# Conv-LSTM, state-space mixer and experts on eight cores: recurrence waits reordered, chunk steps of TensorE grouped by array shape

## The chip, the cores and the metric

The kernel runs on the 8 cores of one Trainium2 chip, each on 8 of the 64 images, with no exchange between cores. The metric is device microseconds of the slowest core. Before the change three runs gave a median of 718.0 us (717.88 to 719.28).

## What is computed

The input is x (64, 64, 32, 32). Three layers follow one another, each added to its input:

```
h, c = h0, c0                      # skewed image, 63 diagonals of up to 32 rows
for diagonal: gates = W1 h + W0 shift(h) + Wi x + b ; i, g, f, o = split(gates)
              h_new = c * sigmoid(o) ; c_new = sigmoid(f) * c + sigmoid(i) * tanh(g)
x += unskew(h)
tokens: x += mamba(LN(x), fwd) + reverse(mamba(reverse(LN(x)), bwd))   # 4 heads of 32, state 32
        y_chunk = (C B^T * exp(segsum)) (x dt) + C state * exp(cumsum) ; state = state * decay + B^T (x dt decay)
x += sum of the top 2 of 8 experts, weighted by the router
```

Each core takes a pair of 128-token-wide streams at a time: two images times two directions, called streams q = 0 to 3 (q // 2 is the direction e, q % 2 the image b).

## The kernel before, in words

**Recurrence** (about 38 to 146 us). A Python loop over n = 0 to 62 writes out every diagonal on each engine. TensorE (lines 427 to 446) fills the PSUM banks of diagonal n, which alternate with n's parity: bank 0/1 holds gate o, 2/4 gate f, 3/5 gates i and g. It first adds the biases (8 bf16 products), then the image (8 fp32), then the two taps of h (16 fp32), o and i ahead of f and g. All are 64x64 tiles of the array, and an fp32 product is two records in the trace. Its first product waits for c_ready of diagonal n-2, its h products for h_ready of n-1. ScalarE takes sigmoid of o (L785), sigmoid of f and i (L788), tanh of g (L789). VectorE makes h (L1056), f*c (L1059), i*g in two halves (L1064) and the new c (L1067). From n = 36 on it also does one setup operation behind each diagonal.

A wait written ahead of an instruction is either carried by it or stands as an instruction of its own in the queue. Of several waits the first one written is carried. h writes gate_done, gate_mm, c_ready, resid_done in that order; the new c writes c_part, then h_ready.

**Pairs.** Four image pairs follow (`pairs`, L103): front(0), chunks(0), then for each later pair its front, with the late part (norm, router, experts) of the pair before laid between its steps by the table SCHED, and its chunks, in which the next pair's start is laid (BEHIND). A front is a list of 40 fills: a fill is one PSUM bank, written by TensorE (`fill`, L493), read by ScalarE (`fill`, L825) or VectorE; four banks rotate, and fill j waits until fill j-4 is read. Fills 0 to 3 are B and C, 4 to 11 x, 12 to 19 z (one fp32 product of 128x128 with 512 columns each, whose weights are zero in one half of the rows), 20 to 27 the decays (a bf16 product with U), then transposes. ScalarE writes U for all four streams (L851, 4 of 128x1024) behind its fill 8. Before fill 10 it waits for the late part's centred norm (L794).

**Chunk steps.** `chunks` runs k = 0 to 7, for four streams. On TensorE, in this order (L721 to 752):

- `decays` of k+1 (L672 128x128 with 512 columns, bf16, and for each stream two masks of 128x64, L674); waits for the exponentials of k,
- `outputs` of direction 0: for each stream 4 products within the chunk (L697, 128x32 tiles) and 4 carried from the state (L702, 32x32 tiles),
- `states` of direction 0 (L712, 128x32 tiles), `outputs` of direction 1,
- `scores` of k+1, direction 0 (L685, 32x128 tiles, bank 4), `states` of direction 1, `scores` of direction 1, which waits for direction 0.

ScalarE takes the exponential of each decay bank (L962), VectorE multiplies it by the scores (L1290), and after the chunk's products adds the skip (L1298) and updates the state (L1307, or L1305 at k = 0). `outputs` and `states` of k+1 write the banks that these read, so TensorE waits for y_skip and st_done. The next pair's transposes and norm are laid in by quarters 4k+q.

Of the kernel before, what the change touches and what calls it, by code (L numbers as in the profile page):

```python
# [7 lines left out]
BF16 = mybir.dt.bfloat16  # L8
ALU = mybir.AluOpType
# [107 lines left out]
def build(nc, d, out):  # L117
    with ExitStack() as ctx:
# [13 lines left out]
        cols, acol, ones_di = sb("cols", [P, C_END]), sb("acol", [P, 1]), sb("ones_di", [P, C])  # L132
        biasrow, ones_bf = sb("biasrow", [P, 2 * NE], BF16), sb("ones_bf", [P, Q], BF16)
# [55 lines left out]
        U = carve(NST * T // 2).bitcast(BF16).rearrange("p (q t) -> p q t", q=NST)  # L189
# [66 lines left out]
        u_done = signal("u_done", NST)  # L256
# [9 lines left out]
        y_mm, st_mm, st_done = signal("y_mm", NST * NCH), signal("st_mm", 2 * NCH), signal("st_done", NST * NCH)  # L266
# [27 lines left out]
        SETUP = 16  # L294
# [111 lines left out]
        def _(pe):  # L406
# [21 lines left out]
            for n in range(DIAGS):  # L428
# [4 lines left out]
                if n >= 2:  # L433
                    pe.wait_ge(c_ready, n - 1)
# [58 lines left out]
            def fill(t, j):  # L493
                what, b, u, e = fills[j]
                if j >= FB:
                    await_(pe, read_by[j - FB][0], t, read_by[j - FB][1])
# [15 lines left out]
                elif what == "z":  # L512
                    ins = mm(o, wz[:, e, :], xs[:, c0 + e:c0 + e + HALF], start=True, stop=True)  # L513
                elif what == "e":
                    await_(pe, u_done, t, 2 * e + b + 1)
                    ins = mm(o, sele[:, 2 * e + b, :], U[:, 2 * e + b, us], start=True, stop=True)
# [148 lines left out]
            def decays(t, k):  # L665
# [4 lines left out]
                for q in range(NST):  # L670
                    c = chunk(q, k)
                    mm(ps[:, q, :], U[:, q, Q * c:Q * c + Q], V[:, c, :, :], start=True, stop=False, skip_group_check=True)  # L672
# [5 lines left out]
            def scores(t, k, e):  # L678

                c, p0 = chunk(2 * e, k), 64 * e  # L680
                if e:
                    await_(pe, g_half, t, k + 1)
                for b in range(2):
# [5 lines left out]
            def outputs(t, k, e):  # L689

                c, bank = chunk(2 * e, k), 6 + e
                for q in (2 * e, 2 * e + 1):
                    ys = slice(Q * (q % 2), Q * (q % 2) + Q)
                    await_(pe, m_done, t, NST * k + q + 1)
                    for h in range(HEADS):
                        hs = slice(32 * h, 32 * h + 32)
# [24 lines left out]
            def chunks(t, before, behind):  # L721
# [805 lines left out]
```

## Time and profile before

| | us |
|---|---|
| three runs, median (lowest to highest) | 718.0 (717.88 to 719.28) |
| the profiled execution | 719.08 |
| its span on the slowest core (core 4) | 717.0 |
| spans of the eight cores | 711.0 to 717.0 |
| PE busy / PEld / DVE / ACT / POOL | 602.4 / 329.9 / 457.5 / 335.9 / 189.6 |
| recurrence | 38 to 146 |
| chunk stretches, first scores product to next stage | 211.8 to 267, 342.1 to 397.4, 471.4 to 526.7, 601.6 to 656.5 |
| fronts 2 to 4, with the late part of the pair before | 75.1, 74.0, 74.9 long |
| last late part | 656.5 to 717.0 |

PE is TensorE's matrix products, PEld its weight loads, DVE VectorE, ACT ScalarE, POOL GpSimd. A busy engine is one with an instruction in flight. "Idle before, releaser" says how long the engine stood before an instruction and whose semaphore ended that; "issue" means that the profile shows no such semaphore.

### The profile page before, as it was taken

The numbers are of one execution on the slowest core, as the hardware profiler recorded it, in microseconds if no ns is written. First come the engines' busy times: TensorE is split into PE (matmuls) and PEld (weight loads), VectorE is DVE, ScalarE is ACT, GpSimd is POOL, SyncE is SP. The second block draws the span as 40 slices with busy tenths as digits, with TensorE's granted clock in tenths as the row PEclk, the third lists the DMA queues.
The fourth block names the chain that finished last, engine by engine and source line by source line (L and its number), as shares of the span: only waits on it lengthen the run. The fifth ranks groups of instructions, "written<-read, shape, count | busy, mean of one in ns | idle before, by whom it ended". The sixth has DMA issues, their size and how long they took to land.

```text
span 716.9 us, 19755 instructions; the slowest of 8 cores (711.0 to 717.0 us)
## 1 busy us (share of the span) xinstructions
PE 602.4 (84%) x8516; PEld 329.9 (46%) x8516; DVE 457.5 (64%) x1019; ACT 335.9 (47%) x647; POOL 189.6 (26%) x255
## 2 busy tenths in 40 slices
PE   0089997738979999899999998999999899998257
PEld 0077776622455543464545344455534454553142
DVE  0758888535457665767676485776757587663544
ACT  0244444245753559660445877243578633334100
POOL 0101232100543430612533033243311523441100
PEclk9999999757999999979999998999999889999659
DMA  8100001110401000520110052010004111000021
GB/s 231 65 3 5 4 5 49 37 42 16 102 1 31 3 2 1 117 59 1 30 32 2 2 117 59 2 31 2 2 2 100 39 39 30 3 3 2 0 59 30
DMA packets 10023, 24.39 MB, mean 34 GB/s; under 512 B 2360, under 2 KB 5584, under 8 KB 8912
## 3 DMA queue, kind: packets, MB, share of 16 engines
q1 hardware_dynamic: 8400, 21.57, 12.4%
q10 hardware_dynamic: 1536, 1.55, 0.8%
q8 instruction: 67, 1.10, 0.7%
q14 instruction: 20, 0.16, 0.1%
HBM read 6.87 MB, written 3.67 MB: 15 GB/s over the span
## 4 chain that ended last, share of the span: by engine, by line
PE 63%; DVE 19%; ACT 9%; issue 5%; ACTq 2%; DMA 1%; DVEq 0%; POOLq 0%; POOL 0%
PE ps L511 6%; PE ps L697 6%; PE ps L702 5%; PE ps L672 5%; PE ps L685 5%; PE ps L424 5%; PE ps L612 4%; PE ps L513 4%; PE ps L674 4%; PE ps L531 4%; DVE sb_work L1064 3%; PE ps L596 3%; PE ps L506 3%; PE ps L712 2%; PE ps L457 2%
## 5 line engine op out<-in xcount | busy, mean ns | idle before, releaser
L962 ACT ACTIVATE sb_work<-ps 128x512 f32<-128x512 f32 x128 | 71.6, 596 | 85.2 <-PE ps L674 85.1
L424 PE MATMUL ps<-sb_work 64*64 64x4 f32 (+31 forms) x3024 | 87.3, 256 | 4.4 <-issue 4.4
L1290 DVE TENSOR_TENSOR sb_work<-sb_work,ps 128x512 f32<-128x512 f32 x128 | 79.9, 680 | 3.8 <-PE ps L685 3.8
L1400 POOL TENSOR_TENSOR sb_work<-sb_work 128x256 f32<-128x256 f32 x64 | 46.5, 726 | 130.7 <-DVE sb_work L1298 130.7
L424 PEld LDWEIGHTS ps<-sb_work 64*64 64x64 f32 x3024 | 75.2, 147 | 7.1 <-issue 4.8
L1298 DVE SCALAR_TENSOR_TENSOR sb_work<-sb_work,sb_cols,ps 128x256 f32<-128x256 f32 x64 | 30.7, 480 | 65.3 <-PE ps L712 65.3
L1349 POOL TENSOR_TENSOR sb_work<-sb_work,sb_hdelta 128x512 bf16<-128x512 f32 x32 | 37.3, 1200 | 112.0 <-DVE sb_work L1136 112.0
L1384 POOL TENSOR_TENSOR sb_work<-sb_work 128x256 f32<-128x256 f32 x64 | 45.4, 732 | 46.3 <-DVE sb_work L1169 46.3
L511 PE MATMUL ps<-sb_work,sb_wc 128*128 128x512 f32 x128 | 57.3, 597 | 0.0
L697 PE MATMUL ps<-sb_work 128*32 128x128 f32 x1024 | 52.6, 284 | 3.1 <-DVE sb_work L1290 3.1
L1239 DVE TENSOR_TENSOR sb_work<-sb_work,ps 128x512 f32<-128x512 f32 x64 | 41.1, 683 | 21.7 <-PE ps L596 21.7
L672 PE MATMUL ps<-sb_work 128*128 128x512 bf16 x128 | 49.8, 389 | 0.2
L1336 POOL TENSOR_TENSOR sb_work<-sb_work 128x4 f32<-128x4 f32 (+31 forms) x63 | 22.6, 358 | 101.9 <-DVE sb_work L1056 101.9
L702 PE MATMUL ps<-sb_work 32*32 32x128 f32 x896 | 47.8, 283 | 0.0
L685 PE MATMUL ps<-sb_work 32*128 32x128 f32 x256 | 45.2, 296 | 2.5 <-DVE sb_work L1169 2.5
L457 PE MATMUL ps<-sb_ident,sb_work 128*128 128x128 f32 x128 | 24.5, 339 | 22.6 <-DVE sb_work L1100 18.8
L836 ACT ACTIVATE sb_work<-ps,sb_cols 128x512 f32<-128x512 f32 x48 | 31.2, 683 | 16.8 <-PE ps L511 14.6
L513 PE MATMUL ps<-sb_work,sb_wz 128*128 128x512 f32 x64 | 34.2, 686 | 5.7 <-ACT sb_work L836 5.7
L685 PEld LDWEIGHTS ps<-sb_work 32*128 32x128 f32 x256 | 33.0, 185 | 12.6 <-issue 5.6
L674 PE MATMUL ps<-sb_mask,sb_ident_bf 128*64 128x256 bf16 x256 | 38.4, 297 | 0.0
L511 PEld LDWEIGHTS ps<-sb_work,sb_wc 128*128 128x128 f32 x128 | 23.4, 189 | 31.6 <-issue 30.9
L898 ACT ACTIVATE sb_work<-ps 128x512 f32<-128x512 f32 x8 | 4.8, 597 | 69.3 <-PE ps L612 69.3
(171 smaller groups left out, 1065.6 us busy)
## 6 DMA issues: line engine op xcount, KB each, us to landing
sb_work<-sb_work SPq DMA_DIRECT2D x48, 256.0 KB, 4.7
out<-sb_work SPq DMA_DIRECT2D x8, 256.0 KB, 3.2
sb_work<-t_scratch SPq DMA_DIRECT2D x3, 512.0 KB, 4.1
sb_work<-in_x SPq DMA_DIRECT2D x4, 256.0 KB, 7.7
sb_work<-in_x ACTq DMA_DIRECT2D x4, 256.0 KB, 6.5
t_scratch<-sb_work SPq DMA_DIRECT2D x1, 768.0 KB, 5.0
sb_reset<-in_reset SPq DMA_DIRECT2D x1, 512.0 KB, 7.7
sb_work<-in_share_of SPq DMA_DIRECT2D x1, 512.0 KB, 7.9
```

The source lines that it names most:

```text
L424: ins = mm(to, w, rhs[rows], start=start, stop=stop, skip_group_check=True, tile_position=(C * h, C * (h ^ GATE_AT[g][3])))
L511: ins = mm(o, wc[:, e, jj, 0:DI], xs[:, a:a + HALF], start=jj == 0, stop=jj == 1)
L513: ins = mm(o, wz[:, e, :], xs[:, c0 + e:c0 + e + HALF], start=True, stop=True)
L672: mm(ps[:, q, :], U[:, q, Q * c:Q * c + Q], V[:, c, :, :], start=True, stop=False, skip_group_check=True)
L674: ins = mm(ps[m:m + MB, q, :].rearrange("p (h t) -> p h t", h=HEADS)[:, :, m:m + MB], ident_bf[:, m:m + MB], mask[:, q // 2, :, :], start= ...
L685: ins = mm(ps[:, 4, Q * q:Q * q + Q], BCS[p0:p0 + 32, b, Q * c:Q * c + Q], C4[p0:p0 + 32, q, Q * c:Q * c + Q], start=True, stop=True, tile ...
L697: ins = mm(ps[hs, bank, ys], XDT[:, q, c, hs], LMS[k % 2][:, q, h, :], start=True, stop=k == 0, skip_group_check=True, tile_position=(0, 3 ...
L702: ins = mm(ps[hs, bank, ys], ST[hs, q, :], ED[hs, q, Q * c:Q * c + Q], start=False, stop=True, skip_group_check=True, tile_position=(32 * ...
L962: do(LMS[k % 2][:, q, :, :], ps[:, q, :].rearrange("p (h t) -> p h t", h=HEADS), ACT.Exp, bias=0.0).then_inc(exp_done.sem, 1)
L1290: tt(LM[:, q, :, :], LM[:, q, :, :], ps[:, 4, Q * q:Q * q + Q].unsqueeze(1).to_broadcast([P, HEADS, Q]), ALU.mult).then_inc(m_done.sem, 1)
L1384: tt(hv(XDEC[:, k % 2, 2 * e:2 * e + 2, :]), hv(XDT[:, 2 * e:2 * e + 2, c, :]), ZT[:, c, 2 * e:2 * e + 2, HEADS:2 * HEADS].unsqueeze(3).to ...
L1400: tt(SZ[:, qs, cs], SZ[:, qs, cs], XC[:, qs, cs], ALU.mult).then_inc(yg_done.sem, 1)
```

## The change

- Recurrence: on VectorE h writes its wait for c_ready first. On TensorE the bias and image products of o and i come first and wait for c_part of diagonal n-2 (i*g is done); those of f and g follow and wait for c_ready.
- U: one tile of 1024 columns for all four streams, written by one ScalarE instruction with scale and bias columns `ucol`, which one more setup operation sums. The decay product takes only the 32 rows of its stream (tile 32x128).
- z: each product takes only the 64 rows in which its weights are not zero (tile 64x128); the fills of e = 0 and 1 follow each other, and the first waits for both banks.
- Chunk steps: `outputs` is split into `within` and `carried`. The step is now: within (4 streams), states (4), carried (4), scores of k+2, decays of k+3. Scores wait for all of m_done of the step before. VectorE multiplies k+1 ahead of the skip and state of k. Exponentials of k+2 wait for `within` of k alone. ScalarE's laid-in work moves behind the next step's exponentials.

```diff
 for two in GATE_ORDER:
+    if n >= 2:
+        pe.wait_ge(*((c_part, 3 * (n - 1)) if two == GATE_ORDER[0] else (c_ready, n - 1)))
     for g in two:
         tiles(n, None, g, ones_bf[:, 0:N], N, g != GATE_G, False)
-for two in GATE_ORDER:
     for g in two:
         tiles(n, 0, g, XN[...], G4 * inside, False, False)
...
+if n:
+    dve.wait_ge(c_ready, n)
 dve.wait_ge(gate_done, 3 * n + 1)
 dve.wait_ge(gate_mm, 4 * n + 1)
-if n:
-    dve.wait_ge(c_ready, n)
...
-ins = mm(o, wz[:, e, :], xs[:, c0 + e:c0 + e + HALF], start=True, stop=True)
+ins = mm(o, wz[rows, e, :], xs[rows, c0 + e:c0 + e + HALF], start=True, stop=True,
+         skip_group_check=True, tile_position=(rows.start, 0))
...
-for q in range(NST):
-    do(U[:, q, :], REM, ACT.Identity, scale=col(C_UA + q), bias=col(C_UB + q))
+do(U, REM, ACT.Identity, scale=ucol[:, 0:1], bias=ucol[:, 1:2])
...
-mm(ps[:, q, :], U[:, q, Q * c:Q * c + Q], V[:, c, :, :], start=True, stop=False, ...)
+mm(ps[:, q, :], U[rows, Q * c:Q * c + Q], V[rows, c, :, :], start=True, stop=False, ...,
+   tile_position=(rows.start, 0))
...
-scores(t, 0, 0)
 decays(t, 0)
-scores(t, 0, 1)
+scores(t, 0, e)  # e = 0, 1
+decays(t, 1)
+scores(t, 1, e)
+decays(t, 2)
 for k in range(NCH):
-    if k + 1 < NCH:
-        decays(t, k + 1)
     if k:
         await_(pe, y_skip, t, 2 * k)
         await_(pe, st_done, t, NST * k)
-    await_(pe, xdec_done, t, 2 * k + 2)
-    outputs(t, k, 0)
-    begin(behind, 4 * k)
-    states(t, k, 0)
-    begin(behind, 4 * k + 1)
-    outputs(t, k, 1)
-    scores(t, k + 1, 0)
-    begin(behind, 4 * k + 2)
-    states(t, k, 1)
-    scores(t, k + 1, 1)
+    for q in range(NST):
+        within(t, k, q)
+    await_(pe, xdec_done, t, 2 * k + 2)
+    for e in range(2):
+        states(k, e)
+    begin(behind, 4 * k)
+    if k:
+        for q in range(NST):
+            carried(k, q)
+    begin(behind, 4 * k + 1)
+    if k + 2 < NCH:
+        for e in range(2):
+            scores(t, k + 2, e)
+    begin(behind, 4 * k + 2)
+    if k + 3 < NCH:
+        decays(t, k + 3)
     begin(behind, 4 * k + 3)
```

## Rows read from the trace of the kernel before

**Rows 1.** The page: granted TensorE clock in the 40 slices, in tenths
```profile
PEclk9999999757999999979999998999999889999659
```

**Rows 2.** Busy us by stretch: start:end, length, PE, PEld, DVE, ACT, POOL, PEclk
```profile
211.80:267.00 55.20, 54.42 (x916) 28.93 (x920) 39.11 (x87) 26.55 (x47) 22.99 (x32) 1.00 0.04 12
601.60:656.50 54.90, 53.29 (x896) 27.40 (x896) 34.08 (x81) 21.09 (x36) 22.98 (x32) 0.97 0.05 12
656.50:717.00 60.50, 33.87 (x174) 15.65 (x174) 26.56 (x52) 10.38 (x17) 3.92 (x3) 0.74 0.11 27
```

**Rows 3.** Timeline of two diagonals: start us, us, what, [idle before, releaser]
```profile
91.07 0.29 DVE L1067 TENSOR_TENSOR sb_work<-ps,sb_work 128x128 f32<-128x128 f32 x1
...
91.42 0.14 PEld L424 LDWEIGHTS ps<-sb_ones_bf,sb_work 64*64 64x64 bf16 x8 [0.31 <-DVE sb_work L1067]
...
91.50 1.32 PEld L424 LDWEIGHTS ps<-sb_work 64*64 64x64 f32 x48
...
91.57 0.29 DVE L1056 TENSOR_TENSOR sb_work<-sb_work,ps 128x128 f32<-128x128 f32 x1 [0.20 <-PE ps L424]
...
92.19 0.61 DVE L1064 TENSOR_TENSOR sb_work<-ps,sb_work 64x128 f32<-64x128 f32 x2
...
92.68 0.26 ACT L785 ACTIVATE ps<-ps 128x128 f32<-128x128 f32 x1 [0.67 <-PE ps L424]
...
92.83 0.29 DVE L1067 TENSOR_TENSOR sb_work<-ps,sb_work 128x128 f32<-128x128 f32 x1
...
93.17 0.37 ACT L788 ACTIVATE ps<-ps 128x256 f32<-128x256 f32 x1 [0.23 <-PE ps L424]
...
93.58 0.30 DVE L1059 TENSOR_TENSOR ps<-ps,sb_work 128x128 f32<-128x128 f32 x1
```

**Rows 4.** Timeline of VectorE on a late diagonal
```profile
105.13 0.27 DVE L1056 TENSOR_TENSOR sb_work<-sb_work,ps 128x104 f32<-128x104 f32 x1
```

**Rows 5.** Timeline of TensorE's weight loads over one chunk step
```profile
243.63 0.10 PEld L672 LDWEIGHTS ps<-sb_work 128*128 128x128 bf16 x1
...
243.96 0.11 PEld L674 LDWEIGHTS ps<-sb_mask,sb_ident_bf 128*64 128x64 bf16 x2 [0.23 <-issue]
...
244.19 0.16 PEld L697 LDWEIGHTS ps<-sb_work 128*32 128x32 f32 x8
...
244.54 0.15 PEld L702 LDWEIGHTS ps<-sb_work 32*32 32x32 f32 x8 [0.20 <-issue]
...
245.60 0.22 PEld L712 LDWEIGHTS ps<-sb_work 128*32 128x32 f32 x16 [0.20 <-issue]
...
245.72 0.17 PEld L697 LDWEIGHTS ps<-sb_work 128*32 128x32 f32 x8
...
247.14 0.52 PEld L685 LDWEIGHTS ps<-sb_work 32*128 32x128 f32 x4 [0.20 <-issue]
...
247.78 0.22 PEld L712 LDWEIGHTS ps<-sb_work 128*32 128x32 f32 x16
```

**Rows 6.** Timeline, runs of one instruction: x fills, score products, exponentials
```profile
176.42 14.01 PE L511 MATMUL ps<-sb_work,sb_wc 128*128 128x512 f32 x32
...
215.40 2.48 DVE L1290 TENSOR_TENSOR sb_work<-sb_work,ps 128x512 f32<-128x512 f32 x4 [0.96 <-PE ps L685]
...
216.08 2.25 ACT L962 ACTIVATE sb_work<-ps 128x512 f32<-128x512 f32 x4 [0.72 <-PE ps L674]
```

**Rows 7.** Timeline of the second image pair's front
```profile
293.14 4.62 ACT L851 ACTIVATE sb_work<-sb_work,sb_cols 128x1024 bf16<-128x1024 f32 x4
...
302.16 7.12 PE L513 MATMUL ps<-sb_work,sb_wz 128*128 128x512 f32 x12 [1.90 <-ACT sb_work L836]
...
302.58 1.57 ACT L836 ACTIVATE sb_work<-ps 128x512 f32<-128x512 f32 x3
...
306.18 1.22 DVE L1100 SCALAR_TENSOR_TENSOR sb_work<-sb_work 128x1024 f32<-128x1024 f32 x1 [3.40 <-POOL sb_work L1357]
...
309.33 1.04 PE L457 MATMUL ps<-sb_ident,sb_work 128*128 128x128 f32 x8
```

More of the change, by code:

```diff
@@ L494, in fill @@
                 what, b, u, e = fills[j]
-                if j >= FB:
-                    await_(pe, read_by[j - FB][0], t, read_by[j - FB][1])
+                if j >= FB and (what != "z" or e == 0):
+                    ahead = j - FB + (what == "z")
+                    await_(pe, read_by[ahead][0], t, read_by[ahead][1])
                 o, bank = ps[:, j % FB, :], j % FB
@@ L670, in decays @@
                 for q in range(NST):
-                    c = chunk(q, k)
-                    mm(ps[:, q, :], U[:, q, Q * c:Q * c + Q], V[:, c, :, :], start=True, stop=False, skip_group_check=True)
+                    c, rows = chunk(q, k), stream(q)
+                    mm(ps[:, q, :], U[rows, Q * c:Q * c + Q], V[rows, c, :, :], start=True, stop=False, skip_group_check=True,
+                       tile_position=(rows.start, 0))
+                for q in range(NST):
                     for m in range(0, Q, MB):
@@ L682, in scores @@
                     await_(pe, g_half, t, k + 1)
+                elif k:
+                    await_(pe, m_done, t, NST * k)
                 for b in range(2):
@@ L687, in scores, with within, carried, states @@
                 ins.then_inc((g_mm if e else g_half).sem, 1)
[L689 to L696, printed above, removed]
[L697 to L703 removed]
+            def within(t, k, q):
+                c, bank, ys = chunk(q, k), 6 + q // 2, slice(Q * (q % 2), Q * (q % 2) + Q)
+                await_(pe, m_done, t, NST * k + q + 1)
+                for h in range(HEADS):
+                    hs = slice(32 * h, 32 * h + 32)
+                    ins = mm(ps[hs, bank, ys], XDT[:, q, c, hs], LMS[k % 2][:, q, h, :], start=q % 2 == 0, stop=k == 0,
+                             skip_group_check=True, tile_position=(0, 32 * h))
+                ins.then_inc(ya_mm.sem, 1)
+            def carried(k, q):
+                c, bank, ys = chunk(q, k), 6 + q // 2, slice(Q * (q % 2), Q * (q % 2) + Q)
+                for h in range(HEADS):
+                    hs = slice(32 * h, 32 * h + 32)
+                    ins = mm(ps[hs, bank, ys], ST[hs, q, :], ED[hs, q, Q * c:Q * c + Q], start=False,
+                             stop=True, skip_group_check=True, tile_position=(32 * h, 32 * h))
+                if q % 2:
                     ins.then_inc(y_mm.sem, 1)
[L706 removed]
+            def states(k, e):
                 c, bank = chunk(2 * e, k), 6 + e
@@ L734, in chunks @@
                         await_(pe, st_done, t, NST * k)
+                    elif before is not None:
+                        await_(pe, outs_done, before, 2)
+                    for q in range(NST):
+                        within(t, k, q)
+                    await_(pe, xdec_done, t, 2 * k + 2)
+                    for e in range(2):
+                        states(k, e)
+                    begin(behind, 4 * k)
+                    if k:
                         if k == 1:
@@ L901, in norm_square_late @@
                 if ahead is not None:
-                    await_(act, u_done, ahead, NST)
+                    await_(act, u_done, ahead, 1)
                 norm_square(t, 1)
```

78 lines of the change are left out of this document (41 added, 37 removed).

## The prediction

> **What bounds it.** I read the page first, for the clock by slice [rows 1], then busy times by stretch [rows 2], then timelines inside the stretches that the change touches. [Rows 2] say where TensorE is the limit: in a chunk stretch it is busy 54.42 of 55.20 us while VectorE is busy 39.11, and in the last one, where no next pair is laid in, 53.29 against 34.08. After 656.5 us TensorE is busy 33.87 of 60.50 us; the change touches nothing there.
>
> In the recurrence two loops are equally long [rows 3]. VectorE's: a new c starts at 91.07, the next at 92.83, that is 1.76 us in which it stands idle only for the 0.20 us ahead of h (91.57). TensorE's, over two diagonals: c ends at 91.36, the weight loads of the next but one diagonal start at 91.42, sigmoid of f and i at 93.17, f*c at 93.58, and c follows at 94.84 (0.33 to i*g, 0.64 to c, 0.29 for c, as at 92.19 and 92.83). That is 3.48 us, 1.74 a diagonal.
>
> In the chunk step [rows 5] the weight loads show 0.20 to 0.23 us of idle time put down to issue at nearly every change of array shape: 128x128 to 128x64, 128x32 to 32x32, 32x32 to 32x128. From states to within (245.60 to 245.72), both 128x32, there is none.
>
> **Recurrence.** Which wait h carries decides its idle time. The new c carries c_part, the semaphore of the instruction just ahead of it, and starts 0.03 us after i*g ends (92.19 + 0.61 to 92.83); h has c_ready as a separate wait and starts 0.20 to 0.21 us after c [rows 3]. I take 0.03 for h, a gain of 0.17 on VectorE's loop. The gate waits that are now separate are over before c is: the sigmoid of o for the next h ends at 92.94, c at 93.12. Behind h stand f*c and i*g, which need h's place in the queue, and for h wait TensorE's taps and GpSimd's residual sum (not on a bound). On TensorE's loop the products of o and i start when i*g ends, 0.29 us earlier, and their 12 loads take about 0.30 (56 loads from 91.42 to 92.82). The products of f and g then start at c's end plus 0.06, the h products 0.30 later or when h is there, at c's end plus 0.38. They used to start 0.58 behind it (91.42 and 24 of the loads). This loop gains 0.20 on two diagonals, so the slower loop sets 0.10 a diagonal. Over the 34 diagonals from n = 2 to 35 that is 3.4 us. From n = 36 to 57 a setup operation fills the gap, and h shows no idle time [rows 4], so nothing is gained; the added sum for ucol costs about what its like cost, 0.2. I take **-3.5**; the ends are 0 (the gate waits take the gap) and 62 x 0.17 = -10.5.
>
> **Fronts.** z: an fp32 product of 512 columns is two records of 0.43 us (14.01 over 32) [rows 6], so the eight of a front take 6.9. In two row groups a pair takes 0.86, 3.4 for all, if the groups run side by side. But each bank is read by a silu of about 0.6 (three in 1.57, overlapped) [rows 7], eight in 4.9: ScalarE becomes z's bound. In [rows 7] TensorE waits 1.90 us before 302.16 for silus held up by the norm chain; that stays, since this chain hangs on transposes placed earlier. The rest of z would end some 3 us earlier. What is late next is that same chain: its scaling on VectorE ends at 306.18 + 1.22 = 307.40, and the transposes that wait for it stand at 309.33 only because TensorE still does z. They can move to 307.47, 1.86 us. Router, table load, selection and expert work follow them. So -1.85 for each of three fronts; in the first front the bound is silu against product, 8 x (0.86 - 0.61) = 2.0. U falls from four instructions to one (4.62 to 1.2 us), which in fronts 2 to 4 is covered by the same wait for the norm, so I cost it at nothing. No DMA is moved, and GpSimd's order is as it was. The first z product now waits for two banks, with every later fill behind it, but the second is read one silu later, which is in the pair's 1.2. Sum **-7.5**; the ends are -2 (row groups in turn) and -11 (U's saving shows too).
>
> **The chunk step on TensorE**, from [rows 5] and the 0.43 of [rows 6]. A stream's within or carried products are 8 records in 4 tiles side by side, 128 columns of fp32 each: 0.21 us of streaming; with the change of shape the row is 0.35, so a change costs 0.14. Before: decays 4 x 0.55 (0.33 and 0.22), within and carried 8 x 0.35, states 2 x 0.12, scores 2 x 0.64, the change behind the second states 0.14: 6.7, and eight of them are the 54.9 of [rows 2] less the missing carried products of step 0. After:
>
> - within 4 x 0.21 + states 0.24 + change 0.14 = 1.23
> - carried 0.85 + 0.14 = 0.99
> - scores 2 x 0.64, with 0.12 more because direction 1 now waits for direction 0 with nothing between (states stood there, 247.78) = 1.40
> - decay products: 512 columns of bf16 are 0.21 in one row group; four groups side by side, which the carried products do today on 32x32 tiles, 0.25, with their change 0.39
> - masks: eight of 256 columns, two side by side, 0.43 + 0.14 = 0.57
>
> The sum is 4.6, or 2.1 less. The trace has no decay product of this shape: bounded by 0.21 (all at once) and 0.85 (in turn), I take 0.25, by the carried rows. The Trainium skill ("TensorE: Matmul & The Clock Gate", section Why this matters for your kernels) gives four such row tiles a speedup of 3.07 and not 4: the product would take 0.28, and the sum over all 32 steps would be 1 us longer, as an estimate. No row here shows it.
>
> **The chunk stretch.** Not all of 8 x 2.1 comes through. VectorE needs 34.08 us [rows 2], 4.05 to 4.3 a step: four multiplications 2.48 [rows 6] and 1.58 for skip and state. And the prologue grows. With 0.35 us from TensorE's last load to the reader's start (92.82 to 93.17 in [rows 3]), in TensorE's order: decays(0) to 0.95, scores(0) to 2.4, decays(1) behind the exponentials of 0 (0.9 + 2.25 [rows 6]) to 4.1, scores(1) behind all multiplications of 0 (2.7 to 5.2) to 6.7, decays(2) to 7.6, within(0) at 7.7. Then multiplications of 1 end at 9.4, scores(2) run to 10.8, decays(3) to 11.7; within(1) starts at 11.75, within(2) at 16.1, then one step of 4.55 up to within(5) at 29.6. Step 5 has no decays (33.2), at step 6 VectorE is late (multiplications of 7 end at 35.9, skip and state of 6 at 37.5), within(7) starts at 37.6 and the last state is written at 41.5. Scores wait by m_done at the head of TensorE's queue with decays(k+3) and within(k+1) behind them, so each late multiplication is paid in full; I add 1.0 for such hand-overs: 42.5 against 54.9, **-12.4**. In the three stretches with the next pair laid in, VectorE has 5.0 us more (39.11 less 34.08) and TensorE its transposes; the norm's long reductions stand between multiplications that TensorE's scores wait for. ScalarE's laid-in work stands one step further back, so the mean (behind the second multiplication of step 2) waits for a residual copied behind the exponentials of 3. Of these I let 5.5 through: 48 against 55.2, **-7.2 each, -21.6**. Ends: -15 in all (lockstep, below) and -46 (VectorE the only bound).
>
> **Sum.** -3.5 - 7.5 - 12.4 - 21.6 = -45.0. The profiled execution, 719.1 with a span of 717.0, becomes 674.1; it stands 1.1 above the median of 718.0, so 673.
>
> **Rivals.**
>
> 1. *Lockstep.* Bank 4 is single: scores(k+2) wait for the multiplications of k+1, and these for scores(k+1), and TensorE keeps within(k+1) behind both in its queue. If skip and state no longer fit beside scores, a step is 2.48 + 1.40 + 0.36 + 1.58 = 5.8 and not 4.6; over six steps of four stretches 29 us back: 702. For it: VectorE's 39 us of work. Against: carried(k) ends before the multiplications do, so skip can run while scores do.
> 2. *Row groups in turn.* Decay products 0.85, +0.6 a step, 19 us; z gains nothing, 6 us: 698. Against it stand the carried rows.
> 3. *VectorE is the only bound* and TensorE's steps are shorter still (scores of the two directions overlap): 41 and 45 us a stretch, the recurrence -6: 657.
> 4. *The recurrence waits do nothing*: the gate waits fill h's gap. 677.
> 5. *Slower: the clock.* In the chunk stretch the granted clock is 1.00 with TensorE 99% busy, after 656.5 it is 0.74 with it 56% busy [rows 2], and 5 and 7 tenths stand at the recurrence's end [rows 1]. The new stretch has it busy some 36 of 43 us with gaps in the prologue. At 1.2 GHz a step of streaming doubles to 9.2; it exceeds the old 6.7 once two thirds of a step's time are spent there. All four stretches there: 8 x (9.2 - 6.7) x 4 = +80 and 11 off elsewhere, 787; half of them 730. Against: the gaps are short and the busy share stays above 80%. The Trainium skill (same page, section HAM oscillation) says that a TensorE idling between bursts is put back to the low clock; by that rule this rival decides, and the trace agrees only for the last stretch.
>
> **Numbers.** Forecast 0.55 (664 to 684), lockstep 0.17, row groups in turn 0.06, VectorE alone 0.12, no recurrence gain 0.06, clock 0.04. The range runs from 653, just below the third rival, to 700, which takes in the second and half of the lockstep cases. A measurement tells 0.2% (1.4 us) from no change. Faster 0.95, same 0.01, slower 0.04.
>
> **What would show it.** Right: VectorE's idle time ahead of h falls from 0.20 to 0.03 on diagonals 2 to 35, spaced 1.62 to 1.65; chunk stretches of 43 and 48 us with 0.14 to 0.2 idle at four changes a step; decay products starting within 0.05 of each other; z in pairs with ScalarE gapless. Wrong: TensorE idle ahead of scores by m_done, or of within by st_done, more than 0.5 us a step (lockstep); decay products 0.2 apart (in turn); PEclk below 0.9 in the chunk stretches (clock); h idle 0.2 by gate_done (recurrence).

## The result, and the profile after

The changed kernel takes **689.9 us** (median of 4 executions, 688.3 to 696.0) against 718.6 of the kernel before beside it: ratio 0.9616, 95% interval 0.9557 to 0.9675, that is -28.7 us. The forecast was 673, -45. The profiled execution took 696.0 with a span of 694.0 (cores 678.0 to 694.0). In full_rows, h_only, own_work and own_norm (medians 700.6, 739.7, 675.4 and 693.5 us) most executions, those of the kernel before beside them too (median 741.7), had part of their cores at a lower clock, so for these four I give stretches of the profiled execution and no ratio.

The page after (core 1, the slowest), TensorE's and VectorE's busy tenths and the granted clock, 40 slices of the span:

```profile
PE   0079999737988899979888997899899789997257
...
DVE  0758888644617684768678576875876687584544
...
PEclk9999988656876689999989999986999999599559
```

The last row answers to [rows 1]: 5, 6 and 8 tenths now stand inside the chunk stretches, where 9 stood before. The windows show it by stretch, here core 4, columns as in [rows 2] (first stretch, second, last, and what follows):

```profile
208.10:264.30 56.20, 50.18 (x924) 37.28 (x928) 39.62 (x90) 25.88 (x48) 23.09 (x33) 0.76 0.04 11
335.60:388.90 53.30, 46.34 (x924) 34.40 (x928) 39.44 (x90) 26.23 (x49) 23.05 (x33) 0.84 0.08 22
583.00:625.70 42.70, 37.55 (x896) 29.15 (x896) 34.12 (x82) 19.04 (x36) 23.07 (x33) 0.92 0.06 15
625.70:684.80 59.10, 32.63 (x174) 15.40 (x174) 26.27 (x50) 11.12 (x18) 3.66 (x3) 0.75 0.11 27
```

The last chunk stretch fell to 42.7, the others stayed above 50 with the clock at 0.76 to 0.87. So that kernels can be compared, all stretches are measured alike from here on: the recurrence runs from TensorE's first product to the last h, a chunk stretch from its first score or decay product to its last state, a front from there to the next chunk stretch; medians over the cores of the profiled execution, mean granted clock in brackets. For the changed kernel this is its slowest execution, 696.0 us.

| us (clock) | recurrence | fronts 1 to 4 | chunk 1 | chunk 2 | chunk 3 | chunk 4 | last part |
|---|---|---|---|---|---|---|---|
| before | 106.7 | 65.9, 73.6, 73.2, 74.0 | 56.2 (1.00) | 56.2 (1.00) | 56.2 (1.00) | 55.2 (0.97) | 60.0 (0.74) |
| after | 104.0 | 64.2, 71.3, 71.3, 71.3 | 55.5 (0.76) | 53.3 (0.84) | 51.5 (0.87) | 42.6 (0.92) | 59.1 (0.75) |
| rec_only | 101.8 | 64.6, 73.2, 73.2, 73.2 | 56.2 (1.00) | 56.2 (1.00) | 56.2 (1.00) | 55.2 (0.97) | 58.7 (0.75) |
| z_only | 105.8 | 64.3, 71.6, 71.4, 71.4 | 56.2 (1.00) | 56.2 (1.00) | 56.2 (1.00) | 55.2 (0.97) | 58.7 (0.75) |
| fill | 102.2 | 63.5, 71.3, 71.3, 71.8 | 52.7 (0.85) | 48.0 (0.96) | 47.9 (0.96) | 40.7 (1.00) | 61.6 (0.71) |
| fill_start | 101.8 | 63.3, 71.3, 71.3, 71.3 | 53.3 (0.84) | 49.6 (0.93) | 49.6 (0.93) | 43.4 (0.93) | 59.6 (0.74) |
| fill_norm | 102.2 | 63.0, 71.3, 71.3, 71.3 | 55.0 (0.78) | 54.6 (0.81) | 54.6 (0.81) | 45.3 (0.87) | 60.0 (0.73) |
| norm_ends | 102.6 | 63.7, 71.5, 71.4, 71.4 | 61.0 (0.75) | 58.6 (0.81) | 61.0 (0.78) | 46.0 (0.85) | 59.9 (0.73) |
| mask_each | 102.2 | 63.3, 71.3, 71.3, 71.3 | 68.3 (0.74) | 65.3 (0.79) | 65.2 (0.79) | 60.1 (0.77) | 60.3 (0.74) |
| warm_all | 102.2 | 62.0, 71.9, 71.4, 71.3 | 48.8 (0.96) | 48.1 (0.96) | 50.0 (0.93) | 40.7 (1.00) | 54.9 (0.90) |

**The recurrence**, core 4, one diagonal, answers to [rows 3]:

```profile
57.44 0.29 DVE L1091 TENSOR_TENSOR sb_work<-ps,sb_work 128x128 f32<-128x128 f32 x1
57.46 0.11 PEld L426 LDWEIGHTS ps<-sb_ones_bf,sb_work 64*64 64x64 bf16 x4
...
57.77 0.29 DVE L1080 TENSOR_TENSOR sb_work<-sb_work,ps 128x128 f32<-128x128 f32 x1
57.79 0.11 PEld L426 LDWEIGHTS ps<-sb_ones_bf,sb_work 64*64 64x64 bf16 x4
```

The h product (L1080) starts 0.04 after c ends, as forecast, and TensorE's first loads for o and i start beside c (57.46), those for f and g behind it.

**The last chunk stretch**, core 4, TensorE's weight loads of half a step, its products behind the first of these rows, and VectorE's row of the step:

```profile
603.16 0.52 PEld L694 LDWEIGHTS ps<-sb_work 32*128 32x128 f32 x4 [0.20 <-issue]
...
604.78 0.36 PEld L681 LDWEIGHTS ps<-sb_mask,sb_ident_bf 128*64 128x64 bf16 x8 [0.32 <-issue]
605.34 0.81 PEld L706 LDWEIGHTS ps<-sb_work 128*32 128x32 f32 x32 [0.20 <-issue]
...
607.65 0.52 PEld L694 LDWEIGHTS ps<-sb_work 32*128 32x128 f32 x4 [0.20 <-issue]
```

```profile
603.17 1.14 PE L694 MATMUL ps<-sb_work 32*128 32x128 f32 x5
603.95 0.39 PE L677 MATMUL ps<-sb_work 32*128 32x512 bf16 x2
604.15 0.27 PE L694 MATMUL ps<-sb_work 32*128 32x128 f32 x1
604.15 0.39 PE L677 MATMUL ps<-sb_work 32*128 32x512 bf16 x1
604.26 0.38 PE L694 MATMUL ps<-sb_work 32*128 32x128 f32 x2
604.48 0.37 PE L677 MATMUL ps<-sb_work 32*128 32x512 bf16 x1
```

```profile
600.19 2.48 DVE L1315 TENSOR_TENSOR sb_work<-sb_work,ps 128x512 f32<-128x512 f32 x4 [0.30 <-PE ps L694]
...
604.68 2.48 DVE L1315 TENSOR_TENSOR sb_work<-sb_work,ps 128x512 f32<-128x512 f32 x4 [0.30 <-PE ps L694]
```

Step follows step by 4.49 us (603.16 to 607.65, 600.19 to 604.68) where the sum of terms gave 4.6. The decay products (L677) don't even stand together: two of them start (603.95) ahead of scores (L694) that the program has in front of them (604.15, 604.26), and so they hide under the scores. The scores of direction 1 use one of the four row groups. Changes of shape show their 0.2 to 0.3 of issue.

**Where the missing time is.** The second stretch of core 4 from its start, TensorE:

```profile
338.37 0.39 PE L677 MATMUL ps<-sb_work 32*128 32x512 bf16 x4 [0.43 <-ACT sb_work L982]
338.69 0.63 PE L681 MATMUL ps<-sb_mask,sb_ident_bf 128*64 128x256 bf16 x8
340.65 1.29 PE L694 MATMUL ps<-sb_work 32*128 32x128 f32 x5 [1.33 <-DVE sb_work L1315]
...
343.94 1.94 PE L706 MATMUL ps<-sb_work 128*32 128x128 f32 x32
...
356.54 1.08 PE L706 MATMUL ps<-sb_work 128*32 128x128 f32 x32
357.44 0.48 PE L726 MATMUL ps<-sb_work 128*32 128x32 f32 x32
357.85 1.07 PE L715 MATMUL ps<-sb_work 32*32 32x128 f32 x32
361.22 1.34 PE L694 MATMUL ps<-sb_work 32*128 32x128 f32 x5 [2.29 <-DVE sb_work L1315]
```

The scores of step 1 wait 1.33 us for the last multiplication of step 0, those of step 4 wait 2.29 us. The same within products (L706 x32) take 1.94 us behind the first wait and 1.08 us ahead of the second. The windows of that stretch, 3 us each, show the granted clock falling to 0.50 right behind either wait on this core:

```profile
335.60:338.60 3.00, 2.51 (x24) 1.57 (x24) 3.00 (x3) 2.43 (x5) 3.00 (x2) 1.00 0.49 102
338.60:341.60 3.00, 1.61 (x19) 1.06 (x16) 2.00 (x4) 2.06 (x4) 2.21 (x4) 0.98 0.20 72
341.60:344.60 3.00, 3.00 (x32) 1.88 (x34) 1.98 (x4) 0.00 (x0) 0.00 (x0) 0.50 0.00 0
...
359.60:362.60 3.00, 1.33 (x7) 1.14 (x8) 2.98 (x9) 2.60 (x5) 0.97 (x2) 0.90 0.03 10
362.60:365.60 3.00, 3.00 (x35) 1.91 (x38) 2.36 (x4) 0.63 (x2) 1.61 (x3) 0.50 0.00 0
```

On all eight cores the clock falls for the first time 2.6 to 6.0 us into each of the last three stretches, 24 falls in all. The fall isn't always behind the wait. On core 1, third stretch, the products are at their slow times (0.61 us for the four decay products, not 0.39) ahead of it:

```profile
464.08 0.61 PE L677 MATMUL ps<-sb_work 32*128 32x512 bf16 x4 [0.43 <-ACT sb_work L982]
...
466.37 1.85 PE L694 MATMUL ps<-sb_work 32*128 32x128 f32 x5 [0.68 <-DVE sb_work L1315]
```

VectorE's own timeline shows what the second wait is: mean and centre of the next pair stand between two multiplications of step 3, and wait themselves for a residual (L825).

```profile
355.29 1.29 DVE L1315 TENSOR_TENSOR sb_work<-sb_work,ps 128x512 f32<-128x512 f32 x2 [0.30 <-PE ps L694]
357.28 1.22 DVE L1099 TENSOR_REDUCE sb_work<-sb_work 128x16 f32<-128x1024 f32 x1 [0.70 <-ACT sb_work L825]
...
358.74 1.22 DVE L1105 TENSOR_TENSOR sb_work<-sb_work 128x1024 f32<-128x1024 f32 x1
359.88 1.28 DVE L1315 TENSOR_TENSOR sb_work<-sb_work,ps 128x512 f32<-128x512 f32 x2
```

### The profile page after: what moved, and what is told of

Same layout as the page of the kernel before. It is cut to its first block, busy times and chain, and to the rows that moved or that the text cites. A ratio compares the mean times of both kernels' runs of the same rounds, so it can differ in the third digit from the quotient of the medians.

```text
span 694.0 us, 19715 instructions; the slowest of 8 cores (678.0 to 694.0 us)
## 1 busy us (share of the span) xinstructions
PE 561.8 (81%) x8516; PEld 351.3 (51%) x8516; DVE 456.0 (66%) x1020; ACT 318.1 (46%) x635; POOL 188.7 (27%) x255
## 4 chain that ended last, share of the span: by engine, by line
PE 61%; DVE 20%; ACT 10%; issue 4%; ACTq 2%; POOL 2%; DMA 1%; POOLq 0%; DVEq 0%
PE ps L426 14%; PE ps L514 7%; PE ps L694 6%; PE ps L706 5%; PE ps L617 4%; DVE sb_work L1315 4%; PE ps L536 4%; PE ps L715 3%; PE ps L509 3%; PE ps L601 3%; PE ps L681 2%; PE ps L459 2%; DVE sb_work L1105 2%; DVE sb_work L1193 2%; DVE sb_work L1099 1%
## 5 line engine op out<-in xcount | busy, mean ns | idle before, releaser
L982 ACT ACTIVATE sb_work<-ps 128x512 f32<-128x512 f32 x128 | 67.1, 600 | 75.7 <-PE ps L706 65.0
L426 PE MATMUL ps<-sb_work 64*64 64x36 f32 (+31 forms) x3024 | 97.3, 268 | 4.8 <-issue 4.4
L426 PEld LDWEIGHTS ps<-sb_work 64*64 64x64 f32 x3024 | 82.6, 155 | 9.0 <-issue 4.4
L1435 POOL TENSOR_TENSOR sb_work<-sb_work 128x256 f32<-128x256 f32 x64 | 45.9, 727 | 115.8 <-DVE sb_work L1333 115.5
L694 PE MATMUL ps<-sb_work 32*128 32x128 f32 x256 | 53.6, 337 | 15.3 <-DVE sb_work L1315 13.5
L1419 POOL TENSOR_TENSOR sb_work<-sb_work 128x256 f32<-128x256 f32 x64 | 45.5, 733 | 45.3 <-DVE sb_work L1193 45.3
L694 PEld LDWEIGHTS ps<-sb_work 32*128 32x128 f32 x256 | 39.8, 219 | 29.7 <-DVE sb_work L1315 17.5
L706 PE MATMUL ps<-sb_work 128*32 128x128 f32 x1024 | 44.6, 329 | 3.8 <-DVE sb_work L1333 3.8
L706 PEld LDWEIGHTS ps<-sb_work 128*32 128x32 f32 x1024 | 33.1, 131 | 12.8 <-issue 6.7
L426 PE MATMUL ps<-sb_ones_bf,sb_work 64*64 64x128 bf16 (+31 forms) x504 | 31.1, 232 | 6.9 <-ACT sb_work L798 6.3
L917 ACT ACTIVATE sb_work<-ps 128x512 f32<-128x512 f32 x8 | 4.8, 598 | 68.6 <-PE ps L617 68.6
L617 PE MATMUL ps<-sb_work,sb_expert 128*64 128x512 f32 x128 | 34.5, 618 | 0.2 <-DVE sb_work L1263 0.2
L1088 DVE TENSOR_TENSOR sb_work<-ps,sb_work 64x128 f32<-64x128 f32 (+30 forms) x124 | 32.0, 258 | 3.9
```

The source lines that it names most:

```text
L426: ins = mm(to, w, rhs[rows], start=start, stop=stop, skip_group_check=True, tile_position=(C * h, C * (h ^ GATE_AT[g][3])))
L617: ins = mm(ps[C * b:C * b + C, 6 + u, :], expert[:, g, :], XW[(2 * step + b) % NST], start=False, stop=g == PAIRS - 1, skip_group_check=True)
L694: ins = mm(ps[:, 4, Q * q:Q * q + Q], BCS[p0:p0 + 32, b, Q * c:Q * c + Q], C4[p0:p0 + 32, q, Q * c:Q * c + Q], start=True, stop=True, tile ...
L706: ins = mm(ps[hs, bank, ys], XDT[:, q, c, hs], LMS[k % 2][:, q, h, :], start=q % 2 == 0, stop=k == 0, skip_group_check=True, tile_position ...
L982: do(LMS[k % 2][:, q, :, :], ps[:, q, :].rearrange("p (h t) -> p h t", h=HEADS), ACT.Exp, bias=0.0).then_inc(exp_done.sem, 1)
L1419: tt(hv(XDEC[:, k % 2, 2 * e:2 * e + 2, :]), hv(XDT[:, 2 * e:2 * e + 2, c, :]), ZT[:, c, 2 * e:2 * e + 2, HEADS:2 * HEADS].unsqueeze(3).to ...
```

## The experiments

**rec_only: the recurrence's part alone.** The kernel before with

```diff
+                if n:
+                    dve.wait_ge(c_ready, n)
                 dve.wait_ge(gate_done, 3 * n + 1)
                 dve.wait_ge(gate_mm, 4 * n + 1)
-                if n:
-                    dve.wait_ge(c_ready, n)
```

and TensorE's waits (c_part for o and i, c_ready for f and g) as in the change.

> The kernel before with the recurrence part alone (h carries the wait for c; TensorE's products of o and i wait for i*g only, those of f and g for c). Prediction's step: h's idle time 0.20 to 0.03 on VectorE, TensorE's loop of two diagonals 0.20 shorter, 0.10 a diagonal over 34 diagonals: the recurrence stretch 106.7 to 103.3, the whole 714.5 to 715.5. In the changed kernel that stretch is 104.0, so if nothing else helps it there: 106.7 to 104.0 here too. Rival (the gate waits fill h's gap): 106.7 stays and the whole is 718.

714.0, ratio 0.9958 (0.9947 to 0.9970): -3.0 us. The mean spacing of h's starts from diagonal 3 to 34 (the last start less the first, by 31, median of cores) fell from 1.718 to 1.620, h's idle time from 0.202 to 0.034. The recurrence stretch fell by more than the 3.4 expected, from 106.7 to 101.8 (105.7 in z_only, which has the old recurrence).

**h_only: VectorE's order alone**, TensorE's waits as before.

> The kernel before with the order of h's waits on VectorE alone; TensorE's products still wait for c. rec_only gained 3 us. By the prediction TensorE's loop of two diagonals is unchanged by this part, 1.74 a diagonal against 1.76, so only 34 x 0.02 = 0.7 us comes through: 716.7 against 717.4. Rival (VectorE's loop alone sets the diagonal): all 3 us, 714.3, recurrence stretch 102.5 as in rec_only.

The spacing is 1.663: of the 0.098 us a diagonal, 0.055 come from h's wait and 0.043 from TensorE's. Neither expectation holds: h alone gives more than half. VectorE's loop was the longer one on more diagonals than I let it be. Two diagonals together take 3.41 us in the kernel before on nearly all from n = 4 to 26 and 3.48 at n = 30; h_only has 3.24 up to n = 12, 3.32 at n = 20 and again 3.48 at n = 30, rec_only 3.24 throughout. TensorE's loop of 3.48 is there on the widest diagonals only. The one undisturbed execution of h_only took 716.9 us, that of the kernel before beside it 717.6; one of each is too few for a size.

**z_only: z in two row groups alone.**

```diff
-                    ins = mm(o, wz[:, e, :], xs[:, c0 + e:c0 + e + HALF], start=True, stop=True)
+                    rows = slice(C * e, C * e + C)
+                    ins = mm(o, wz[rows, e, :], xs[rows, c0 + e:c0 + e + HALF], start=True, stop=True,
+                             skip_group_check=True, tile_position=(rows.start, 0))
```

> The kernel before with the z products alone in two row groups (the decay row U stays as it was). Prediction's step: the two of a pair run side by side, z ends some 3 us earlier in each front, of which 1.85 come through in fronts 2 to 4 and 2.0 in the first: fronts 65.9/73.6/73.2/74.0 to 63.9/71.8/71.4/72.2, the whole 710.5. In the changed kernel the fronts are 64.2/71.3/71.3/71.3; if the single instruction for U has a share in that, fronts 2 to 4 here stay 0.5 us or more above 71.3. Rival (row groups in turn): fronts unchanged, 717 to 718.

712.6, ratio 0.9944 (0.9925 to 0.9962): -4.0 us. The products of a pair run side by side. In the first front the sixteen records take 4.58 us (core 5) where they took 7.17 before:

```profile
188.94 4.58 PE L515 MATMUL ps<-sb_work,sb_wz 64*128 64x512 f32 x16 [0.73 <-ACT sb_work L839]
```

Fronts 2 to 4 are 1.6 to 1.8 shorter than in rec_only, whose fronts are those of the kernel before, against a term of 1.85: the norm's transposes start 8.98 us behind the first z product, on the heels of the scaling (8.93), and not 10.94 behind it (core 4, fourth front). The first front gains 0.3 (1.6 against the kernel before's own 65.9), not 2.0, though from its first z product to the last silu it takes 5.7 in place of 7.8; what stands ahead of z and behind it came out 0.9 longer each, and why is open. The single instruction for U adds nothing measurable (71.6/71.4/71.4 against 71.3).

**fill: unread products where TensorE waits.** The changed kernel with

```diff
+            def idle_work(out, n):
+                for i in range(n):
+                    mm(out, XDT[:, i % NST, 0, :], XDT[:, 0, 1, :], start=False, stop=True, skip_group_check=True)
...
                 decays(t, 1)
+                idle_work(ps[:, 5, 0:Q], 6)
                 for e in range(2):
                     scores(t, 1, e)
...
+                    if k == 2 and behind is not None:
+                        await_(pe, res_done, behind, 2)
+                        idle_work(ps[:, 5, 0:Q], 6)
                     if k + 2 < NCH:
```

> The changed kernel with work that nobody reads put where TensorE stands idle: six fp32 products of 128 columns into bank 5 ahead of the scores of step 1, and six ahead of the scores of step 4 where the next pair is laid in (behind its residual). They cost TensorE up to 1.3 us each time if it was not idle. Theory clock (the 16 us missing against the forecast are TensorE at 1.2 GHz after its idle gaps of 1.3 and 2.3 us in these two places): the granted clock of the chunk stretches rises from 0.76/0.84/0.87/0.92 to 0.93 or more, the stretches fall from 55.5/53.3/51.5 to 48 to 50 and the last from 42.6 to 41, the whole to 672 to 680. Theory wait (VectorE's laid-in work holds TensorE, the clock is beside the point): the stretches stay within 1 us whatever the clock does, the whole 688 to 692.

**676.0**, ratio 0.9434 (0.9417 to 0.9451): 13 us less than the changed kernel by the ratios (0.0182 of 718), for more work. Its second stretch on core 4, TensorE and two windows:

```profile
329.75 1.60 PE L732 MATMUL ps<-sb_work 128*128 128x128 f32 x12
331.29 1.14 PE L694 MATMUL ps<-sb_work 32*128 32x128 f32 x5
...
333.46 1.08 PE L706 MATMUL ps<-sb_work 128*32 128x128 f32 x32
```

```profile
329.10:332.10 3.00, 2.94 (x31) 2.34 (x27) 2.00 (x4) 2.06 (x4) 2.21 (x4) 1.00 0.20 72
332.10:335.10 3.00, 2.74 (x80) 2.11 (x80) 2.30 (x4) 1.08 (x3) 0.00 (x0) 1.00 0.03 5
```

The scores start 5.21 us into the stretch (326.08 to 331.29) as against 5.07 without the products (335.58 to 340.65), so this place isn't passed sooner; only the clock stayed at 1.00, and within took 1.08 in place of 1.94. The theory that the waits alone hold TensorE up is out. Of the 24 falls within the first 7 us of the last three stretches one is left. The first stretch stayed below what was expected (0.85, 52.7), and a short fall 40 us into stretches 2 and 3, behind waits of 0.6 and 0.5 us, came on most cores.

**fill_start and fill_norm: each of the two places alone.**

> Of the two additions of the run fill only the first: six unread products ahead of the scores of step 1. fill took the chunk stretches from 55.5/53.3/51.5/42.6 to 52.7/48.0/47.9/40.7. If each gap costs by the clock that follows it, this one alone gives the last stretch 40.7 (no next pair stands in it) and the three others about half of their gain: 54/50.5/49.5; the whole 680 to 684. If the first gap alone matters, 676; if only the second, 688 with the last stretch at 42.6.

> Of the two additions of the run fill only the second: six unread products ahead of the scores of step 4, behind the next pair's residual. The last stretch stays at 42.6, the three others get the other half: 54/51/49.5; the whole 681 to 685. Low clock 4 to 11 us into every stretch stays, that behind the norm goes.

686.4 (0.9559, 0.9543 to 0.9576) and 691.1 (0.9640, 0.9624 to 0.9656). Against the changed kernel's 0.9616 that is -4, +2, and together -13. The interval of the changed kernel is 4 us wide to either side, so neither half alone is told from nothing; that they don't add up to 13 is. Both are outside their expectations. In the second stretch of fill_norm five of eight cores show the second fall of the clock all the same, after the first had moved everything behind it. In fill_start 7 of the 24 stretches show the first, 4.1 to 4.3 us in, though its wait is filled and those left ahead of it are 0.26 and 0.43; four of these are last stretches, 46.2 long where the other four cores have 40.7. A place that is filled makes a fall there rarer; it doesn't rule it out, nor fix where the clock stands on arriving.

**norm_ends: VectorE's norm steps at the ends of rounds.**

```diff
-    c_mean=9, c_centre=9, c_var=16, c_root=20, c_scale=21, c_residual0=10, c_residual1=11, c_square0=21, c_square1=29, c_square=11,
+    c_mean=11, c_centre=11, c_var=15, c_root=17, c_scale=19, c_residual0=10, c_residual1=11, c_square0=21, c_square1=29, c_square=13,
```

> The changed kernel with VectorE's norm steps for the next pair moved from between the multiplications of a step to its end, behind skip and state: mean and centre from behind the second multiplication of step 3 to the end of step 2's round, variance, root and scale likewise. Nothing is left out. Theory wait: TensorE's idle time of 2.3 us ahead of the scores of step 4 falls below 0.8, and each of the three stretches gets 1.5 to 3 us shorter: the whole 681 to 685. Theory clock: the same and the second stretch of 1.2 GHz goes with it, 3 to 5 us each, the whole 675 to 681, while the low clock in the prologue (4 to 11 us into each stretch) stays. Both wrong (the wait only moves, as VectorE's work of a step with the mean in it is 6.5 us against TensorE's 4.6 wherever it stands): 688 to 691.

714.4, ratio 0.9962 (0.9947 to 0.9977): 25 us worse than the changed kernel, outside all three expectations. The profile names what I had overlooked (core 2, TensorE, then ScalarE):

```profile
357.26 1.47 PE L694 MATMUL ps<-sb_work 32*128 32x128 f32 x8
363.51 0.61 PE L677 MATMUL ps<-sb_work 32*128 32x512 bf16 x4 [4.78 <-ACT sb_work L982]
```

```profile
361.43 1.06 ACT L814 ACTIVATE sb_work<-sb_work 128x1024 f32<-128x1024 f32 x1 [4.79 <-DVE sb_work L1105]
```

The scores' wait went, and the decay products of step 5 wait 4.78 us for exponentials of step 4: ScalarE's square (L814) stood ahead of two of them and waited for the centred image, now a round later. That isn't all of the 25 us: the next decay products wait 2.2 to 2.5 us too, and the last stretch, in which no norm stands, grew from 42.6 to 46.0 by its clock alone.

**own_norm: the same with ScalarE's square behind those exponentials** (c_square=15, c_var=19, c_root=21, c_scale=23, c_turn_normed0=24), on own_work below, with no unread products at that place.

> own_work with VectorE's norm steps at the ends of the rounds of steps 2, 4 and 5 (mean and centre; variance; scale), as norm_ends had them, but with ScalarE's square behind all exponentials of step 4, which norm_ends had ahead of two of them, and without the unread products ahead of the scores of step 4. Theory: norm_ends lost its 24 us by that square alone (TensorE 4.78 us idle ahead of the decays of step 5, then 1.2 GHz); with it gone TensorE is nowhere idle over 1.5 us and each of the three stretches is 0 to 1.5 us shorter than in own_work: the whole 661 to 666. Rival (the lump of 2.9 us at the end of a round delays the next multiplications wherever it stands, and without the unread products the clock falls behind it): the three stretches 50 to 54, the whole 672 to 682.

Chunk stretches 2 and 3 take 54.5 and 53.8 against 47.9 and 47.8 of own_work (clock 0.87 and 0.89 against 0.96): the rival. TensorE waits again ahead of scores and of decays (core 0, second stretch):

```profile
368.86 1.85 PE L715 MATMUL ps<-sb_work 32*128 32x128 f32 x5 [2.02 <-DVE sb_work L1340]
...
380.29 0.61 PE L698 MATMUL ps<-sb_work 32*128 32x512 bf16 x4 [2.50 <-ACT sb_work L1007]
```

The lump of mean and centre was late in each of the three places tried. The unread products were taken out in the same run, so the 6 us are of both.

**mask_each: the old order of the decays, on fill.**

```diff
                 for q in range(NST):
                     c, rows = chunk(q, k), stream(q)
                     mm(ps[:, q, :], U[rows, Q * c:Q * c + Q], V[rows, c, :, :], start=True, stop=False, skip_group_check=True,
                        tile_position=(rows.start, 0))
-                for q in range(NST):
                     for m in range(0, Q, MB):
```

> The run fill with the decay products put back into the order of before: a stream's product and then its masks, so that the products (still of 32 rows each) no longer stand together. By the terms of the prediction: six more changes of shape at 0.14, and four products of 0.21 in turn in place of 0.25 for all, +1.4 us a step on TensorE. Where TensorE is the bound (steps 1 to 5 of the last stretch) the step of 4.5 becomes 5.9 and the last stretch 40.7 becomes 48 to 50; all four: the whole 676 to 706 to 712. If VectorE is the bound in the stretches with the next pair (rival), these grow by 3 to 5 only and the whole is 692 to 698. If regrouping by shape is worth nothing and the products start together anyway: 676 to 680.

**745.0**, ratio 1.0381 (1.0367 to 1.0395), slower than the kernel before. The last stretch on core 4:

```profile
620.00:680.20 60.20, 56.83 (x908) 39.21 (x908) 34.31 (x82) 19.63 (x36) 23.07 (x33) 0.77 0.04 11
```

At a mean of 0.77 some 0.46 of the 60.2 us, 27.7, ran at 1.2 GHz. If all of that was streaming the clock cost 13.8, and 46.4 would be left, 5.7 above fill's 40.7. By this estimate the order cost 5.7 or more (7 to 9 were expected) and the clock up to 13.8, which no expectation had. This fall has no wait ahead of it: TensorE is busy 56.83 of 60.20 us, with no gap above 0.3 us before the last step (core 2). The kernel before has the same order of product and masks with products of 128 rows, and 0.97.

**full_rows: decay products of 128 rows, on fill**, in the new order (U again in four copies, each zero outside its stream).

```diff
-                    mm(ps[:, q, :], U[rows, Q * c:Q * c + Q], V[rows, c, :, :], start=True, stop=False, skip_group_check=True,
-                       tile_position=(rows.start, 0))
+                    mm(ps[:, q, :], U[:, q, Q * c:Q * c + Q], V[:, c, :, :], start=True, stop=False, skip_group_check=True)
```

> The run fill with the decay products back on 128 rows each (U in four copies of which each is zero outside its stream, as before the change), the order by shape kept. The prediction prices the four row groups side by side at 0.25 us and in turn at 0.85: +0.6 us on each of 32 steps, and -0.14 as the change of shape ahead of them is none, so the last stretch 40.7 to 43 to 45, the three with the next pair 48 to 50 to 52, and the whole 676 to 688 to 694. Rival (mask_each ran at a clock of 0.74 to 0.79 without idle time, so products of few rows cost clock by themselves, and 128 rows keep it up): the clock stays at 0.96 or more and the whole is 680 to 686. If it is VectorE that bounds, 677 to 679.

The last stretch takes 45.9 at a clock of 1.00 on all eight cores against 40.7 at 1.00, a little above the 43 to 45 expected: the row groups are worth 5.2 us, 0.65 a step, where the prediction's two prices, 0.85 and 0.25, differ by 0.6 (0.46 with the change of shape that falls away). In stretches 2 and 3 they are worth 2.7, 50.7 against 48.0, and there the clock stood at 1.00 all through on five and seven of the eight cores, with the same kind of waits as in fill (0.76 and 0.60 us on core 0). That is the rival's clock, and none of the 24 stretches has a fall in its first 7 us.

**warm_all: unread products in the other long gaps too**, 4 to 24 at a time on the identity: in the first front, ahead of the first chunk stretch, and in the last part ahead of the squares, the transposes and the shares, spread there over the semaphores that count the norm's and the selection's steps.

> The run fill with unread products (128 columns fp32, on the identity) in TensorE's other long gaps too: in the first front (ahead of the transposes of the normed image, of raw_dt, and ahead of the first spreading of U), ahead of the first stretch, and behind the last stretch, ahead of the squares, the sum's transposes, the experts' transposes and the shares. Theory clock: granted clock of the first front 0.79 to 0.95, of the first chunk stretch 0.85 to 0.95, of the last part 0.71 to 0.9; first stretch 52.7 to 48.5, first front 63.5 to 61, last part 61 to 57: the whole 665 to 669. Rival (there TensorE's streaming is beside the path, and the products are in its way): 674 to 680.

**667.2**, ratio 0.9301 (0.9278 to 0.9324), the fastest measured. The first stretch falls from 52.7 to 48.8, the last part from 61.6 to 54.9, on core 4:

```profile
565.50:606.20 40.70, 37.52 (x916) 29.65 (x916) 33.97 (x82) 18.97 (x36) 23.05 (x33) 1.00 0.06 16
606.20:661.00 54.80, 43.88 (x272) 27.61 (x274) 26.29 (x50) 11.01 (x18) 3.66 (x3) 0.89 0.12 29
```

In the last part the clock was 0.74 in [rows 2] with TensorE busy for 33.87 us; it is busy for 43.88 and done 5 us sooner. The clock isn't held everywhere: two cores fell in the last stretch (46.2 at 0.85), and the third has a median of 50.0.

**own_work: within of step 0 in place of unread products.**

> The run warm_all with the gap ahead of the scores of step 1 filled by TensorE's own work: within of step 0 for the first three streams goes there in place of the six unread products, the fourth and the states of step 0 behind the scores. Theory: the clock stays at 0.95 or more and 0.6 to 0.9 us of work leaves each prologue: each stretch 0.5 to 1 us shorter (48.8/48.1/50.0/40.7), the whole 667.2 to 663.5 to 665.5. Rival (the prologue is bound by VectorE and ScalarE, the place of within(0) is indifferent): 667. Rival (within's small tiles in turn with waits between them do not hold the clock): a granted clock of 0.5 4 to 11 us into each stretch again, 674 to 678.

The last three stretches take 47.9, 47.8 and 40.6 against 48.1, 50.0 and 40.7, at a clock of 0.96 to 1.00: TensorE's own products hold it there as the unread ones do (3 of the 24 stretches have a fall in their first 7 us, 5 of 24 in warm_all). In the first stretch core 3 shows a fall of 20 us (0.76, 55.4 long) that warm_all has on no core. But nothing is won by moving them, as TensorE now waits 1.04 us ahead of the scores of step 2: the prologue is VectorE's and ScalarE's. Undisturbed cores span 655.9 to 663.8 us against 658.6 to 668.1, no difference that I would claim.

## Why the prediction was right and wrong

The whole came out at 689.9, outside the 664 to 684 of the forecast case and inside the range of 653 to 700. That it lies in the range is luck: the part above 684 was kept for rivals 1 and 2, and neither came. By stretches of the profiled executions, against the terms of the sum:

- **Recurrence**, -3.5: measured -3.0 alone. Rival 4 is out. The mechanism is as told; the split between the two loops was not (0.055 and 0.043 a diagonal, where the working let TensorE's loop set all).
- **Fronts**, -7.5: -4.0 by the times of z_only (2.7 to 5.4). The three later fronts gave their 1.6 to 1.8, in the way that was told. The first front's -2.0 did not come through, 0.3: z itself gave 2.1, and the rest of that front grew by as much.
- **Chunk step on TensorE**, 6.7 to 4.6: 4.49. In the prologue the four decay products stand in 0.39 us together (338.37, within 0.01 of each other), and rival 2 (in turn) is out.
- **Last chunk stretch**, -12.4: 55.2 to 42.6, -12.6. It was right by two errors that cancel: at full clock it is 40.7, and the prologue at 1.2 GHz put 1.9 back.
- **The three stretches with the next pair**, -7.2 each: -0.7, -2.9, -4.7, 8.3 in all. This is the step that failed, and it holds 13.3 of the 16.3 us between forecast and measurement. With the clock at 0.96 in fill these stretches take 48.0 and 47.9, on the scale on which before takes 56.2, a gain of 8.2 where 7.2 stood. That is again two errors that cancel: the allowance of 5.5 for the laid-in work measured 7.3 (48.0 less 40.7; 6.3 on two cores of own_work, 46.9 less 40.6 at a clock of 1.00), on a last stretch that was 1.8 shorter at full clock than the 42.5 told. What the sum had nothing for is TensorE's clock.
- **Lockstep** (rival 1) and **VectorE alone** (rival 3) are out: at full clock the step is 4.49, neither 5.8 nor VectorE's 4.05.
- **The clock** (rival 5) had a chance of 0.04 and all or half of the stretches as its dose. The mechanism was the one that decided the size, at a smaller dose: mean clocks of 0.76 to 0.92 are 16 to 48% of a stretch at 1.2 GHz (twice the shortfall from 1.00). "The gaps are short and the busy share stays above 80%" was the argument against, and both are true of the trace after (busy for 50.18 of 56.20 us in the first stretch); it did not protect. The sign named for it, a clock below 0.9 in the chunk stretches, showed in three of four. It was to be seen before, too: the prediction has the trace agree for the last stretch only, but in [rows 7] the twelve z records behind a wait of 1.90 us take 7.12 us, 0.59 each, where [rows 6] give 0.43, and in [rows 1] 7 and 8 tenths stand in each of the later fronts. The window shows why (kernel before, core 4, behind the wait that ends at 302.16):

```profile
302.10:304.10 2.00, 1.94 (x4) 1.00 (x5) 0.69 (x1) 2.00 (x5) 1.32 (x3) 0.81 0.00 0
304.10:306.10 2.00, 2.00 (x3) 0.66 (x2) 0.00 (x0) 0.65 (x2) 2.00 (x1) 0.50 0.00 0
```

The Trainium skill ("TensorE: Matmul & The Clock Gate", section HAM oscillation) tells of a TensorE that idles between bursts and is put back to the low clock each time, with longer waits than these. Here falls came with waits of 1.33 and 2.29 us, and with these filled 23 of the 24 first falls were gone.

The waits aren't the whole of it. Falls came ahead of the wait (core 1) and with it filled (7 of 24 in fill_start), in a prologue whose decay and score products are of 32 rows; none came in full_rows, which has the same unread products and decay products of 128 rows. Open: why products of few rows in turn bring the clock down without any gap (mask_each), what each of the two has in the prologue's fall, and how much of the changed kernel's loss would be gone with 128 rows and its waits left in, which was not tried.

## What to carry to other kernels

A shorter step on TensorE lays bare waits that its own work used to cover; ask of each what the clock does behind it, look for a wait like it in the trace that you have, and cost the work that follows at 1.2 GHz too. Where a wait cannot go, work that nobody reads, or work that is due anyway, can hold the clock most of the time, and so shorten a kernel by adding to it (689.9 to 676.0 and 667.2 here). Before moving an engine's step past others, list what on every other engine waits for it: moving VectorE's mean to the end of the round before cost 25 us, in part by way of ScalarE's queue.

## What the runs showed of the hardware beyond this

- The granted clock fell to 0.50 behind waits of 1.3 and 2.3 us in a stretch in which TensorE was else busy, and came back 10 and 7 us later (core 4, second stretch).
- It fell too with no wait, where single bf16 products of 32 rows alternated with masks: 0.77 over 60.2 us with TensorE busy for 56.83.
- A place at which it falls in one core need not be one in another: in the second stretch of fill_norm the second fall is there on cores 0 to 4 and not on 5 to 7, with the same program.
- Products on other row groups start while a neighbour's products still stream, and ahead of products that the program has in front of them: decay products at 603.95 with scores behind them at 604.15 and 604.26.
